# High parts of h taken straight from the banks, gate products behind the first ups, and the second biases added in the weighing

## The diff under test

- `h3_high` is written straight from the two banks, one half by ScalarE and one by VectorE; the full `h3` is made from the banks behind it, and `h3_low` behind that.
- The gate products stand behind the first ups, and the first ups run as eight products with `h3_high` and then four with `h3_low`. The keep-clock run ahead of them has 10 blocks in place of 14.
- VectorE makes the relu of block 1 of expert 0. The exp of the gate is made behind the first relu of expert 1.
- On VectorE the making of the expert weights stands behind the low parts of expert 0; on TensorE the turn of the weights stands behind up(3), and ScalarE copies `ewT` behind the second relu of expert 3.
- `BOTH_CAST` is 5: ScalarE casts both halves of expert 5 too.
- The second biases come as columns and are added in the weighing by `scalar_tensor_tensor`; their products with `ewT`, the rows in SBUF, a memset, a multiplication and a load are gone.

```diff
@@ -31,7 +31,7 @@
 
 
 WARM = {"start": 38, "shift": 3, "silu": 1, "hT0": 6, "v": 4, "end0": 3, "wo0": 2, "x1": 36, "stats1": 13,
-        "f": 19, "stats2": 1, "h1": 4, "end1": 12, "wo1": 1, "xf2": 25, "stats3": 8, "h3": 14}
+        "f": 19, "stats2": 1, "h1": 4, "end1": 12, "wo1": 1, "xf2": 25, "stats3": 8, "h3": 10}
 
 PE_ORDER = (
     "P0 W7 V0 R0,R1 P1 R3,R2 P2 R4 R5 S0 R6,R7 C1,C0 P3 R9,C2,R8,C3 S1 M0 R11,C5,R10,C4 A0 R12,C6,R13,C7 W3 S2 "
...
@@ -96,13 +96,20 @@
 
 
 POOL_MASKED = 3 * GH
-BOTH_CAST = 6
+BOTH_CAST = 5
 PARTS = 3
 
 GA, SB, CB, GB = range(4)
 
 C_COL, BV, G1, B1, G2, B2, LOW_Q, LOW_K, STACK_B = 0, 1, 3, 4, 5, 6, 7, 8, 9
 NV = STACK_B + 2 * GROUPS * 4
+RELUS = 4
+DVE_RELU = (0, 1)
+
+
+def relus_by(e, j):
+
+    return e * RELUS + j + 1 - ((e, j) >= DVE_RELU)
 
 
 def build(nc, io, out):
...
@@ -541,21 +541,24 @@
 
 
             act.wait_ge(xT_full, 2 * NT + 1)
-            act.activation(h3[:, 0:P], xT_bank[0][:, 0:P], ACT.Identity, bias=cols[:, B2:B2 + 1],
+            act.activation(h3_high[:, 0:P], xT_bank[0][:, 0:P], ACT.Identity, bias=cols[:, B2:B2 + 1],
+                           scale=cols[:, G2:G2 + 1]).then_inc(h3_high_done, 1)
+            act.wait_ge(h3_high_done, NT)
+            act.activation(h3[:, P:T], xT_bank[1][:, 0:P], ACT.Identity, bias=cols[:, B2:B2 + 1],
                            scale=cols[:, G2:G2 + 1]).then_inc(h3_done, 1)
-            act.wait_ge(h3_done, NT)
-            act.activation(h3_high[:, :], h3[:, :], ACT.Copy).then_inc(h3_high_done, 1)
 
             def relus(e):
                 hb = hid[e % 2]
                 for j in range(NJ):
+                    if (e, j) == DVE_RELU:
+                        continue
                     act.wait_ge(up_full, e * NJ + j + 1)
                     if e >= 2 and j == 0:
 
                         act.wait_ge(low_done, 2 * (e - 1))
                     act.activation(hb[:, j, :], up_bank[j][:, 0:T], ACT.Relu,
                                    bias=cols[:, NV + e * NJ + j:NV + e * NJ + j + 1]).then_inc(hid_done, 1)
-                    if e == 0 and j == 0:
+                    if e == 1 and j == 0:
                         act.wait_ge(ew_step, 2)
                         act.activation(t_exp[:, :, :], t_dif[:, :, :], ACT.Exp).then_inc(t_exp_done, 1)
                     if e and j == NJ - 1:
...
@@ -564,9 +567,9 @@
                             if e >= PARTS and pair == 0:
 
                                 act.wait_ge(down_full, e - PARTS + 1)
-                            act.wait_ge(hid_done, e * NJ + js.stop)
+                            act.wait_ge(hid_done, relus_by(e, js.stop - 1))
                             act.activation(hid_p[e % PARTS][0][:, js, :], hb[:, js, :], ACT.Copy).then_inc(high_done, 1)
-                    if e == 1 and j == NJ - 1:
+                    if e == 3 and j == 1:
                         act.wait_ge(ewT_full, 1)
                         act.activation(ewT[:, :], turn_bank[:, 0:T], ACT.Copy).then_inc(ewT_done, 1)
 
...
@@ -755,10 +758,15 @@
 
 
             dve.wait_ge(xT_full, 2 * NT + 2)
-            dve.tensor_scalar(h3[:, P:T], xT_bank[1][:, 0:P], cols[:, G2:G2 + 1], cols[:, B2:B2 + 1], ALU.mult, ALU.add).then_inc(h3_done, 1)
+            dve.tensor_scalar(h3_high[:, P:T], xT_bank[1][:, 0:P], cols[:, G2:G2 + 1], cols[:, B2:B2 + 1], ALU.mult, ALU.add).then_inc(h3_high_done, 1)
+            dve.wait_ge(h3_high_done, NT)
+            dve.tensor_scalar(h3[:, 0:P], xT_bank[0][:, 0:P], cols[:, G2:G2 + 1], cols[:, B2:B2 + 1], ALU.mult, ALU.add).then_inc(h3_done, 1)
             dve.wait_ge(h3_done, NT)
-            dve.wait_ge(h3_high_done, 1)
             dve.tensor_tensor(h3_low[:, :], h3[:, :], h3_high[:, :], ALU.subtract).then_inc(h3_low_done, 1)
+            e, j = DVE_RELU
+            dve.wait_ge(up_full, e * NJ + j + 1)
+            dve.tensor_scalar(hid[e][:, j, :], up_bank[j][:, 0:T], cols[:, NV + e * NJ + j:NV + e * NJ + j + 1], 0.0,
+                              ALU.add, ALU.max).then_inc(dve_relu_done, 1)
 
 
             dve.wait_ge(gate_full, 1)
...
@@ -784,18 +792,25 @@
                     if e >= PARTS:
                         dve.wait_ge(down_full, e - PARTS + 1)
                 else:
-                    dve.wait_ge(hid_done, e * NJ + js.stop)
+                    if (e, js.stop - 1) == DVE_RELU:
+                        dve.wait_ge(dve_relu_done, 1)
+                    dve.wait_ge(hid_done, relus_by(e, js.stop - 1))
                     if e >= PARTS:
                         dve.wait_ge(down_full, e - PARTS + 1)
                     dve.tensor_copy(hp[0][:, js, :], hb[:, js, :]).then_inc(cast_done, 1)
                     dve.wait_ge(cast_done, e + 2 if e else pair + 1)
                 dve.tensor_tensor(hp[1][:, js, :], hb[:, js, :], hp[0][:, js, :], ALU.subtract).then_inc(low_done, 1)
 
+            def second_bias(e):
+
+                return cols[:, NV + E * NJ + e:NV + E * NJ + e + 1]
+
             def weigh(e):
                 dve.wait_ge(down_full, e + 1)
                 if e % (E // 2) == 0:
                     dve.wait_ge(ew_bc_in[e // (E // 2)], 16)
-                dve.tensor_tensor(weighted[:, e, :], down_bank[e % DOWN][:, 0:T], ew_bc[:, e, :], ALU.mult).then_inc(weighted_done, 1)
+                dve.scalar_tensor_tensor(out=weighted[:, e, :], in0=down_bank[e % DOWN][:, 0:T], scalar=second_bias(e), in1=ew_bc[:, e, :],
+                                         op0=ALU.add, op1=ALU.mult).then_inc(weighted_done, 1)
 
             def accumulate(e):
 
...
@@ -810,7 +825,8 @@
                 dve.wait_ge(down_full, e + 1)
                 for t in range(NT):
                     ts = slice(P * t, P * t + P)
-                    dve.tensor_tensor(weighted[:, e, ts], down_bank[e % DOWN][:, ts], ew_bc[:, e, ts], ALU.mult).then_inc(weighted_done, 1)
+                    dve.scalar_tensor_tensor(out=weighted[:, e, ts], in0=down_bank[e % DOWN][:, ts], scalar=second_bias(e),
+                                             in1=ew_bc[:, e, ts], op0=ALU.add, op1=ALU.mult).then_inc(weighted_done, 1)
 
             def expert_weights():
 
...
@@ -836,9 +852,9 @@
                 dve.wait_ge(ew_done, 1)
                 dve.tensor_tensor(ew[:, :, 0:E], picked[:, 0, :, :], picked[:, 1, :, :], ALU.add).then_inc(ew_done, 1)
 
-            expert_weights()
             for pair in range(2):
                 lows(0, pair)
+            expert_weights()
             for e in range(1, E):
                 lows(e, 0)
                 lows(e, 1)
...
@@ -1160,7 +1176,10 @@
                 pe.wait_ge(w_low, e)
                 for j in range(NJ):
 
-                    pe.wait_ge(hid_done, (e - 1) * NJ + j + 1)
+                    if (e - 1, j) == DVE_RELU:
+                        pe.wait_ge(dve_relu_done, 1)
+                    else:
+                        pe.wait_ge(hid_done, relus_by(e - 1, j))
                     for p in range(3):
                         ins = up_product(e, j, p)
                     ins.then_inc(up_full, 1)
...
@@ -1168,20 +1187,17 @@
             def first_up():
                 pe.wait_ge(late_in, LATE)
                 keep_clock(WARM["h3"])
-                pe.wait_ge(h3_done, NT)
+                pe.wait_ge(h3_high_done, NT)
+                pe.wait_ge(w_low, E)
+                for i in range(NJ):
+                    for wp in range(2):
+                        pe.matmul(up_bank[i][:, 0:T], W_parts[wp][:, 0, P * i:P * (i + 1)], h3_high[:, :], start=(wp == 0), stop=False)
+                pe.wait_ge(h3_low_done, 1)
+                for i in range(NJ):
+                    pe.matmul(up_bank[i][:, 0:T], W_parts[0][:, 0, P * i:P * (i + 1)], h3_low[:, :], start=False, stop=True).then_inc(up_full, 1)
                 for t in range(NT):
                     ins = pe.matmul(gate_bank[:, E * t:E * (t + 1)], h3[:, P * t:P * (t + 1)], gate_w[:, :], start=True, stop=True)
                 ins.then_inc(gate_full, 1)
-                pe.wait_ge(h3_high_done, 1)
-                pe.wait_ge(w_low, E)
-                for j in range(0, NJ, 2):
-                    for wp in range(2):
-                        for i in (j, j + 1):
-                            pe.matmul(up_bank[i][:, 0:T], W_parts[wp][:, 0, P * i:P * (i + 1)], h3_high[:, :], start=(wp == 0), stop=False)
-                    if j == 0:
-                        pe.wait_ge(h3_low_done, 1)
-                    for i in (j, j + 1):
-                        pe.matmul(up_bank[i][:, 0:T], W_parts[0][:, 0, P * i:P * (i + 1)], h3_low[:, :], start=False, stop=True).then_inc(up_full, 1)
 
             def down(e):
                 if e >= DOWN:
...
@@ -1205,30 +1221,22 @@
                     ins = pe.transpose(turn_bank[:, P * t:P * (t + 1)], ew[:, t, :], ident[:, :])
                 ins.then_inc(ewT_full, 1)
 
-            def second_biases(t):
-
-                if t == 0:
-                    pe.wait_ge(hid_done, (E - 1) * NJ + 2)
-                    pe.wait_ge(b2_done, 1)
```

(28 more changed lines are left out.)

## The program it belongs to

```python
h = _layernorm(x, ln2_g, ln2_b).reshape(B * S, D)
logits = h @ gate_w + gate_b
topv, topi = jax.lax.top_k(logits, TOPK)
gw = jax.nn.softmax(topv, axis=-1)
ew = jnp.sum(jax.nn.one_hot(topi, E, dtype=h.dtype) * gw[..., None], axis=1)
hid = jax.nn.relu(jnp.einsum('td,edf->etf', h, W1) + b1[:, None, :])
out_e = jnp.einsum('etf,efd->etd', hid, W2) + b2[:, None, :]
moe = jnp.einsum('etd,te->td', out_e, ew)
return x + moe.reshape(B, S, D)
```

## Where the time went without the edit

| what | us |
|---|---|
| time, median of 3 runs (95.51 to 95.76) | 95.75 |
| the profiled execution: its own time, its span | 95.75, 94.0 |
| spans of the eight cores | 93.0 to 94.0 |
| busy: PE, DVE, ACT, POOL | 88.1, 65.2, 52.6, 49.8 |
| chain: gate products, from 66.42 | 0.36 |
| chain: first ups (12 products), 66.78 to 68.36 | 1.58 |
| each further up or down (12 products) | 1.43 |
| VectorE begins the logits, at | 67.01 |
| copy of ewT ends at; broadcasts issued at | 71.48; 72.8 and 73.2 |

### Profiler output for the unedited kernel

One profiled execution on the slowest core, in us unless ns is written; L12 is line 12 of the kernel. 1 busy time (PEld: TensorE's weight loads), 2 busy tenths in 40 slices (PEclk: granted clock), 3 DMA queues, 4 the chain that ended last, 5 costly groups with the idle time before them and its releaser, 6 DMA issues.

```text
span 94.0 us, 1885 instructions; the slowest of 8 cores (93.0 to 94.0 us)
## 1 busy us (share of the span) xinstructions
PE 88.1 (94%) x679; PEld 63.3 (67%) x679; DVE 65.2 (69%) x183; ACT 52.6 (56%) x127; POOL 49.8 (53%) x63
## 2 busy tenths in 40 slices
PE   5999999999999898699998999999999999999990
PEld 1366667555756644566574575664899999999980
DVE  0358699879734594489969843455799786998951
ACT  4325364974753134445698767215498986699100
POOL 6259990444999804999999999985100000000000
PEclk9999999999999999999999999999999999999999
DMA  1677688920000060007060000000000082000001
GB/s 28 126 189 264 187 203 222 347 78 3 0 0 7 0 221 5 0 0 223 3 223 7 0 0 0 0 0 0 7 0 3 14 364 75 0 3 0 0 0 56
DMA packets 3769, 6.73 MB, mean 72 GB/s; under 512 B 800, under 2 KB 2352, under 8 KB 3760
## 3 DMA queue, kind: packets, MB, share of 16 engines
q1 hardware_dynamic: 3472, 6.51, 22.2%
q10 hardware_dynamic: 288, 0.10, 0.4%
HBM read 6.47 MB, written 0.14 MB: 70 GB/s over the span
## 4 chain that ended last, share of the span: by engine, by line
PE 77%; DVE 7%; ACT 5%; POOL 5%; issue 3%; DVEq 0%; POOLq 0%
PE bank L866 16%; PE bank L1197 12%; PE bank L1156 11%; PE bank L1030 5%; PE bank L900 4%; PE bank L978 3%; POOL probs L390 3%; ACT probs L479 3%; PE bank L964 3%; PE bank L962 3%; DVE peak L669 3%; PE bank L925 2%; PE bank L903 2%; PE bank L1002 2%; PE bank L1058 2%
## 5 line engine op out<-in xcount | busy, mean ns | idle before, releaser
L866 PE MATMUL bank<-warm 128*128 128x512 bf16 (+3 forms) x75 | 19.5, 380 | 1.1 <-DVE warm L581 1.1
L355 POOL TENSOR_TENSOR W_low<-W,W_high 128x1024 fp32r<-128x1024 f32 x8 | 18.9, 2357 | 0.6
L479 ACT ACTIVATE probs<-bank 128x384 f32<-128x384 f32 (+1 forms) x30 | 14.8, 542 | 7.2 <-PE bank L975 3.8
L353 POOL TENSOR_TENSOR W_high<-W,one 128x1024 fp32r<-128x1024 f32 x8 | 15.2, 1895 | 0.0
L556 ACT ACTIVATE probs<-bank,cols 128x256 f32<-128x256 f32 x32 | 12.6, 482 | 3.5 <-PE bank L1156 2.2
L866 PEld LDWEIGHTS bank<-warm 128*128 128x128 bf16 x75 | 7.8, 112 | 7.2 <-issue 2.2
L669 DVE TENSOR_REDUCE peak<-bank 128x2 fp32r<-128x512 f32 x16 | 10.4, 686 | 1.2 <-PE bank L964 1.2
L664 DVE TENSOR_REDUCE block_peak<-bank 128x3 f32<-128x384 f32 x16 | 8.2, 551 | 1.6 <-PE bank L962 1.5
L792 DVE TENSOR_TENSOR k_stack<-probs,q_stack 128x512 fp32r<-128x512 f32 x12 | 8.0, 691 | 1.6 <-ACT q_stack L568 1.2
L457 ACT ACTIVATE low_part_q<-bank,cols 128x256 fp32r<-128x256 f32 x8 | 4.5, 566 | 6.8 <-PE bank L900 6.8
L1156 PE MATMUL bank<-h_high,W_high 128*128 128x256 f32 x28 | 8.1, 289 | 0.0
(11 more groups left out here) (174 smaller groups left out, 200.5 us busy)
## 6 DMA issues: line engine op xcount, KB each, us to landing
W<-in_experts SPq DMA_DIRECT2D x8, 512.0 KB, 6.1
probs<-ew_rows SPq DMA_DIRECT2D x2, 512.0 KB, 5.1
wmod<-in_L_wmod SPq DMA_DIRECT2D x1, 256.0 KB, 5.9
rows_bc<-in_rows SPq DMA_DIRECT2D x1, 132.0 KB, 5.8
x_in<-in_x SPq DMA_DIRECT2D x1, 128.0 KB, 3.0
wmod<-in_L_wmod SPq DMA_DIRECT2D x1, 128.0 KB, 3.8
w_packed<-in_w_qk SPq DMA_DIRECT2D x1, 128.0 KB, 10.3
w_packed<-in_w_qk SPq DMA_DIRECT2D x1, 96.0 KB, 3.3
```

What stands on the lines that cost most here:

```text
L353: pool.tensor_tensor(W_parts[0][:, e, :], landed, one[:, 0:1].to_broadcast([P, WIDE]), ALU.mult).then_inc(w_high, 1)
L355: pool.tensor_tensor(W_parts[1][:, e, :], landed, W_parts[0][:, e, :], ALU.subtract).then_inc(w_low, 1)
L479: act.activation(p[:, 0:width], ps[:, 0:width], ACT.Exp, scale=SCALE).then_inc(cols_free, 1)
L866: pe.matmul(ps[:, 0:P * m], warm[:, :], warm[:, None, :].to_broadcast([P, m, P]), start=True, stop=True)
```

## Forecast, written ahead of the run

TensorE bounded the kernel before, and its savings alone would give 95.0 us; but the later broadcast makes the products of moe wait for VectorE, +0.45 us in sum. Forecast 96.1 us, range 95.0 to 96.6.

## On the chip

The edit cost 1.2% of the run time.

The changed kernel is slower: 97.05 us (median of 6 runs, 96.46 to 98.2) against 95.71 (95.51 to 97.31) for the kernel before, ratio 1.0124 with a 95% interval of 1.0087 to 1.016. Ratios and their intervals leave out the executions in which a core or a die ran long, such as those of 98.2 and 97.31 us. The profiled execution took 97.14 us with a span of 95.4.

A forecast was written before the change was run, and what follows sets the result against it.

The forecast's parts named there:

- TensorE bounds the stage before: Layer of experts, kernel before: TensorE runs from first gate product at 66.42 us to last product at 91.44 almost without gap.
- The work ahead of the experts saves 0.32 us: TensorE ahead of the experts: keep-clock run shorter by 0.22 us, wait for the second cast gone, perhaps 0.1 us.
- The second biases' products save 0.44 us: TensorE: the products that add the second biases go, taking 0.44 us off its chain.
- the other side, 95.0 us: Broadcast lands by 80.5 us or VectorE catches up, TensorE stays the bound, time 95.0 us; faster was given 0.30.
- The copy of ewT ends at 75.65 us: ScalarE: ewT, copied behind two relus of expert 3, is done near 75.65 us, against 71.48 before.
- The broadcast lands 6.0 us behind the copy: Weights' DMA path: 6.0 us from copy's end to first landed broadcast, 4.7 of it the broadcast; lands near 81.65 us.
- VectorE needs 9.3 us from the first weighing to the end of the last accumulation: VectorE: 10.0 us before, less a 0.45 us cast and 0.58 idle, plus some 0.3 for weighings; done at 90.95 us.
- the seven weighings with a bias column: VectorE: adding the second biases in seven weighings costs some 0.3 us more.
- The products of moe wait for VectorE, +0.45 us in sum: TensorE's last products, begun at 90.55 us before, wait for VectorE till about 91.0; sum +0.45 us.

## Review

### Why the direction was right and the size wrong

Times here count from the turn of xn, the two transposes with which the stage of the experts begins; core 1 is the core whose stage took longest in the traced execution of the changed kernel. The main cause of the slower time is the later path of the gate's weights. The change makes them on VectorE behind the low parts of expert 0, turns them on TensorE behind the up blocks of expert 3 and copies them on ScalarE behind two relus of expert 3, and it also puts the gate products behind the first ups, so the copy starts 10.1 us behind the turn of xn in place of 5.9; the broadcast through DRAM then lands after VectorE has run dry, and VectorE, with no slack from the first weighing on, ends the kernel. The number that shows it: with the turn of the weights alone put 1.1 us and the copy 1.7 us sooner the changed kernel took 95.65 us against 95.65 for the kernel before (ratio 0.9997, 0.9982 to 1.0012), where the change as made had 1.0124. From the other side, the later making, turn and copy alone in the kernel before took 96.05 us against 95.65 (ratio 1.0061, 1.004 to 1.0082); its copy starts at 9.35, and the further 0.75 us of the changed kernel come with the rest of the change.

That the sooner turn gave back only the loss, and no gain, has a cause of its own: TensorE then waited 0.35 us for VectorE to finish the weights and on core 1 reached the products of moe 25.19 us behind the turn of xn, 0.37 later than the 24.82 of the changed kernel with a broadcast that waits for nothing, which took 95.2 us.

Step by step:

- TensorE bounds the stage before: right. It held the chain from the turn of xn to the last product, and all eight cores ended within 0.1 us of each other behind that turn.
- The work ahead of the experts saves 0.32 us (0.22 of the idle run that keeps the clock and 0.1 of a wait): too high. From the turn of xn to the ups of expert 1, the chain took 3.15 us before (65.21 to 68.36) and 3.01 after (66.86 to 69.87): 0.14. The shorter idle run saved its 0.22 us (0.54 for 0.76), but the first twelve products took 1.67 us where they had taken 1.58.
- The second biases' products save 0.44 us: right on TensorE, nearly right in the time. With that part alone in the kernel before, TensorE's chain reached the products of moe 0.45 us sooner (24.89 for 25.34), and the time fell by 0.34 us (95.27 us against 95.61, ratio 0.9963).
- So the other side, 95.0 us with TensorE the bound, was 0.2 too low: with a broadcast that waits for nothing TensorE did bound the kernel again, and it took 95.2 us (ratio 0.9962), and 95.24 with the bias taken out of the weighing too. TensorE reached the products of moe only 0.07 us sooner than with the second biases' part alone (24.82 for 24.89), and in the time nothing of that could be measured.
- The copy of ewT ends at 75.65 us, 10.48 behind the turn of xn: right, 10.47 to 10.50 was measured on the eight cores.
- The broadcast lands 6.0 us behind the copy: this is the step that failed. It was taken from one core of the kernel before, where the first half was issued 1.3 us behind the copy and needed 4.7 us to land. In the changed kernel the first weighing began 6.67 us behind the end of the copy on core 1 and 6.25 on the median core; on core 1 the issue came 1.4 us behind the copy and the transfer took 5.1 us, over the eight cores it took 3.7 to 5.1. The kernel before shows the same spread, 3.8 to 5.0 us, which cost nothing while the first weighing came 2.1 to 3.3 us behind the landing; and the time is that of the slowest core. Forecast for the first weighing was 16.48 us behind the turn of xn; the median core had 16.73 and core 1 17.16.
- VectorE needs 9.3 us from the first weighing to the end of the last accumulation: right, 9.2 (8.8 and 0.42). In it the seven weighings with a bias column were put at 0.3 us and cost 0.43 (8.79 us with the column, 8.36 with the weighing alone made plain).
- The products of moe wait for VectorE, +0.45 us in sum (which makes 96.2; the forecast was put at 96.1): right in kind. On core 1 they started at 26.53, 0.7 later than forecast, and the core ended at 30.08 in place of 28.87, 1.2 us more. Of the 0.76 us that were missing, 0.68 is the landing, and the rest lies behind it, where the last two weighings take 0.60 us in place of 0.49. The time rose by as much, 1.2 us by the ratio and 1.3 between the medians (97.05 against 95.71); the range ended at 96.6. How far the cores' different turns of xn (64.5 to 65.2 on seven of them) add to it from one execution to the next was not traced.

The Trainium skill, "DMA: Bandwidth & Descriptors", "Rules for kernel authors", says to issue a DMA early and to wait on its semaphore late, since its fixed cost then overlaps with compute. The runs agree: the copy and the issue 1.7 us sooner were worth the whole loss, 1.2%. The same page of the Trainium skill, under "Anatomy of one DMA", has a fixed 2.0 us and the bytes at 436 GB/s for another kind of queue than this one; for the 512 KB half that makes an estimate of 3.2 us, and the 3.7 to 5.1 measured here, with eight cores at it, lie above it, so the measurement decides.

### What to carry to other kernels

An operation that feeds a DMA round trip belongs as early as its input allows, however small it is: here two transposes and a copy of 0.4 us, the copy 1.7 us later than need be, cost 1.2 us. But look at every engine that it goes through: the earlier place lay in idle time of ScalarE, while TensorE had to wait 0.35 us there for the weights. Of the kernels here that use the gate's weights and all biases, the quickest was the kernel before with the second biases in the weighing alone, 95.27 us, which leaves the path where it was. Before a path with a transfer in it is made longer, take its slack from the trace (the time from landing to first use) on every core and compare it with the longest transfer of the eight, since the slowest core is the time. And where an engine's row of work has no gap from a wait to the end, what that wait grows by is added in full: on core 2 of the changed kernel the first weighing began at 16.18 and the core ended at 29.06, on core 1 at 17.16 and 30.08.

### What the runs showed of the hardware

The landing of one and the same 512 KB broadcast varied from 3.7 to 5.1 us between the cores of one execution (3.8 to 5.0 before, 4.1 to 5.5 with the turn and copy sooner), and which core is late changes from one execution to the next. Why it varies stays open. In the two of these executions in which one core came 2 to 3 us behind the others and so issued its broadcast alone, that core's was the quickest of the eight (3.7 and 4.1 us), which fits transfers that slow each other, but no run tests it. With the broadcast issued at the start of the stage, the first weighing varied by 0.02 us over the eight cores.

A weighing of 128x256 from a bank took 0.42 us as a product of two tensors and 0.48 us with a bias column added in the same instruction; two weighings of 128x128 took 0.60 in place of 0.49. In sum VectorE pays about 0.5 us, more than the 0.44 of products that it takes off TensorE; the kernel before was still 0.34 us quicker with it, as its VectorE had slack.

In several executions one core reached the turn of xn 2.1 to 3.4 us later than the others (66.83 on core 4 of the changed kernel, 66.66 and 67.97 on one core each of two others), ahead of the stage that this study is about. On core 4 the first projection took 1.22 us where core 0 had 0.70, both at a granted clock of 1.00; on the core with 67.97 the granted clock was 0.50 from 10 to 12 us. What makes such a core late stays open; the comparison of the kernels doesn't rest on it.
